# A fused four-layer transformer block: the 16x8-head attentions get a two-row float32r bias product, a written-out Newton root, and (fourth layer) straight-line code

**Trace summary.** How to read it: one execution, slowest core, us unless ns; L and a number is a source line. 1 busy time by engine, 2 the same in 40 slices (tenths; PEclk the granted TensorE clock), 3 DMA queues, 4 the chain that set the end, 5 groups by cost and what they waited for, 6 DMA issues and landing times. The chain is left out here.

```text
span 1879.6 us, 47573 instructions
## 1 busy us (share of the span) xinstructions
PE 1597.1 (85%) x14893; PEld 1275.7 (68%) x14893; DVE 1273.3 (68%) x3700; ACT 1044.8 (56%) x3515; POOL 878.7 (47%) x1004
## 2 busy tenths in 40 slices
PE   3884669999999994587499998899949899888999
PEld 1673448888888883577366666688936555556888
DVE  4787876666666664126488888766728899878555
ACT  2452127667767672354387786444437777763443
POOL 2675433333333332554466664333389888822220
PEclk8555559999999997799599999999968999999999
DMA  8441139990000001232000000000000000000000
GB/s 298 108 114 42 50 67 129 128 109 0 0 0 0 0 1 54 59 88 59 14 10 9 10 8 6 1 1 1 1 18 17 17 14 15 11 5 2 14 14 19
DMA packets 144735, 71.11 MB, mean 38 GB/s; under 512 B 62576, under 2 KB 135168, under 8 KB 144224
## 3 DMA queue, kind: packets, MB, share of 16 engines
q1 hardware_dynamic: 142112, 64.38, 17.3%
q0 software_dynamic: 2496, 5.13, 0.8%
HBM read 43.30 MB, written 26.18 MB: 37 GB/s over the span
## 5 line engine op out<-in xcount | busy, mean ns | idle before, releaser
L1331 ACT ACTIVATE a_prob<-psum,a_neg_max 128x128 f32<-128x128 f32 x1024 | 281.9, 423 | 36.3 <-DVE a_neg_max L1110 36.0
L955 ACT ACTIVATE a_prob<-psum,a_neg_max 128x128 f32<-128x128 f32 x512 | 180.8, 379 | 126.6 <-DVE a_neg_max L876 126.6
L1110 DVE TENSOR_REDUCE a_neg_max<-psum 128x4 f32<-128x512 f32 x256 | 164.1, 683 | 76.8 <-PE psum L1235 76.8
L1245 PE MATMUL psum<-ident,a_prob 128*128 128x128 f32 x1024 | 164.8, 285 | 35.0 <-DVE a_probT L1117 25.4
L932 POOL TENSOR_TENSOR a_prob<-a_prob,a_rden 128x512 f32<-128x512 f32 x128 | 130.3, 1036 | 124.7 <-DVE a_rden L914 124.7
L1079 POOL TENSOR_TENSOR a_qk_rstd<-a_qk_var,minus_half 128x32 f32<-128x32 f32 x32 | 173.9, 5435 | 29.6 <-DVE a_normed L1148 28.5
L1245 PEld LDWEIGHTS psum<-ident,a_prob 128*128 128x128 f32 x1024 | 114.7, 144 | 72.9 <-ACT a_prob L1331 34.9
L212 POOL TENSOR_TENSOR a_ln_rstd<-a_ln_var,minus_half 128x1 f32<-128x1 f32 x96 | 52.9, 551 | 219.7 <-DVE a_ln_var L207 219.7
L876 DVE TENSOR_REDUCE a_neg_max<-psum 128x4 f32<-128x512 f32 x128 | 82.5, 686 | 102.5 <-PE psum L791 98.9
L2075 DVE TENSOR_TENSOR mlp_wact<-mlp_act,mlp_choice 128x512 f32<-128x512 f32 x128 | 88.5, 692 | 92.4 <-PE psum L1877 91.9
L1915 ACT ACTIVATE mlp_sil<-psum 128x512 f32<-128x512 f32 x128 | 76.6, 598 | 117.7 <-DVE mlp_act L2068 88.0
(11 more groups left out here) (386 smaller groups left out, 4306.4 us busy)
## 6 DMA issues: line engine op xcount, KB each, us to landing
expert_rows<-a_zeros SPq DMA_DIRECT2D x16, 1088.0 KB, 15.2
m_mb<-running_max_rows SPq DMA_DIRECT2D x32, 256.0 KB, 3.4
f_w<-in_experts SPq DMA_DIRECT2D x64, 64.0 KB, 1.8
a_cv<-in_ctxT SPq DMA_DIRECT2D x64, 64.0 KB, 1.8
mlp_x_slot<-expert_rows SPq DMA_DIRECT2D x46, 64.5 KB, 1.9
mlp_w<-in_f_w1b SPq DMA_DIRECT2D x8, 258.0 KB, 4.3
X<-in_x SPq DMA_DIRECT2D x4, 512.0 KB, 6.3
ctxT<-in_ctxT SPq DMA_DIRECT2D x1, 2048.0 KB, 12.3
```

The costliest lines, as they stand in the source:

```text
L955: ins = nc.scalar.activation(prob[:, h, odd, i * P:(i + 1) * P], R.bank[2 + odd][:, i * P:(i + 1) * P], ACT.Exp, bias=neg_max[:, odd, i:i ...
L1110: V.tensor_reduce(neg_max[:, q, :], sc, AX.X, ALU.max, negate=True).then_inc(s["maxed"], 1)
L1245: mm = T.transpose(R.bank[TURN_BANK][:, i * P:(i + 1) * P], prob[:, d, q, i * P:(i + 1) * P], R.ident[:, :])
L1331: ins = nc.scalar.activation(prob[:, d, q, i * P:(i + 1) * P], R.bank[2 + q][:, i * P:(i + 1) * P], ACT.Exp, bias=neg_max[:, q, i:i + 1])
```

**Old kernel.**

| stretch of the span | PE busy | DVE busy | ACT busy | POOL busy | granted PE clock |
|---|---|---|---|---|---|
| 950 to 1160 (third layer's attention) | 199.14 | 180.00 | 167.26 | 128.94 | 1.00 |
| 1410 to 1640 (fourth layer's attention) | 208.84 | 203.31 | 177.73 | 200.36 | 0.98 |

**Task.**

```python
x = x + _L2_xattn_ref(_layernorm(x, axis=-1), ctx_1024, ...)   # third layer, bias bo
x = x + _L2_ffn_ref(_layernorm(x, axis=-1), ...)
x = x + _L3_xattn_ref(_layernorm(x, axis=-1), ctx_1024, ...)   # fourth layer
x = x + _L3_ffn_ref(_layernorm(x, axis=-1), ...)

# inside the fourth layer's attention, per head of q and of k (8 values):
mu = mean(x); var = mean(square(x - mu))
return (x - mu) * rsqrt(var + 1e-5) * ln_g + ln_b
# then softmax(q k^T * sqrt(8)) v, the heads side by side, @ Wp + bp
```

**Patch.** The bias product has a stationary operand of two rows of ones and a moving operand of two rows, the bias in float32r and what rounding left of it; both are float32r, prepared once by VectorE. In the fourth layer the power is an integer guess and three Newton steps, 13 GpSimd instructions in a chain, each waiting for the one before it; VectorE hands over half the variance. All five engines' loops of the fourth layer are written out (`head=B`), so `copy_x` is gone and the projection reads the sequence in place. The third layer keeps its loops.

```diff
+    HEAD = None if kind == 2 else B
...
+        two_ones, bo_high, bo_half = (m.sb(n, P, dt=F32R) for n in ("two_ones", "bo_high", "bo_half"))
...
-                def copy_x(u, d, g):
-                    wait(pool, s["q"], u - 1)
-                    T2(xs[:, d, :], row(R.XNT, u), R.ones[:, :], ALU.mult).then_inc(s["xs"], 1)
-
                 def qk_root(u, d, g):
+
                     pool.wait_ge(s["qk_var"], u + 1)
                     wait(pool, s["qkn"], u - 1)
-                    T2(qk_rstd[:, d, :], qk_var[:, d, :], R.minus_half[:, 0:32], ALU.pow).then_inc(s["qk_rstd"], 1)
+                    link = Chain(pool, s["root"], 12, u)
+                    half, y = qk_var[:, d, :], qk_rstd[:, d, :]
+                    link(nc.gpsimd.tensor_scalar(y.bitcast(I32), half.bitcast(I32), -0.5, float(0x5ef759df), ALU.mult,
+                                                 ALU.add))
+                    for step in range(3):
+                        link(T2(power[:, :], y, y, ALU.mult))
+                        link(T2(power[:, :], power[:, :], half, ALU.mult))
+                        link(nc.gpsimd.tensor_scalar(power[:, :], power[:, :], -1.0, 1.5, ALU.mult, ALU.add))
+                        ins = T2(y, y, power[:, :], ALU.mult)
+                        if step < 2:
+                            link(ins)
+                    ins.then_inc(s["qk_rstd"], 1)
...
-                    run_ticks(pool, B, 1, [(qk_root, 3), (mask_k, TQ + 1), (copy_x, 0), root])
+                    run_ticks(pool, B, 1, [(qk_root, 3), (mask_k, TQ + 1), root], head=B)
...
-                    V.tensor_scalar(qk_var[:, d, :], qk_var[:, d, :], 1.0 / HD ** 3, LN_EPS, ALU.mult, ALU.add) \
+                    V.tensor_scalar(qk_var[:, d, :], qk_var[:, d, :], 0.5 / HD ** 3, 0.5 * LN_EPS, ALU.mult, ALU.add) \
...
-                        (of_two(normalise_heads), S + 2)], body_units=4)
+                        (of_two(normalise_heads), S + 2)], head=B, body_units=4)
...
-                    pe.wait_ge(s["xs"], u + 1)
...
-                    T.matmul(R.bank[0][:, 0:P], xs[:, d, :], w_cen[:, 0:P], start=True, stop=True)
+                    T.matmul(R.bank[0][:, 0:P], R.XNT[:, u, :], w_cen[:, 0:P], start=True, stop=True)
...
-                    T.matmul(y_out, R.ones[0:1, :], W["bo"][0:1, :], start=True, stop=False)
+                    T.matmul(y_out, two_ones[0:2, :], bo_half[0:2, :], start=True, stop=False)
...
-                             (turn_prob(0), S)])
+                             (turn_prob(0), S)], head=HEAD)
...
-                        (of_two(evac_normed), TQ), (evac_centred, Q)], body_units=4)
+                        (of_two(evac_normed), TQ), (evac_centred, Q)], head=B, body_units=4)
```

More of the change, by code:

```diff
@@ L1006, in phase_narrow @@
         names = ("zeros ones q v qe ke ve scores maxed exped ptr ptc_act ptc_dve pv o_link o y res_link bias "
-                 "half xs centred raw qk_link qk_var qk_rstd qkn qkT kT").split()
+                 "half root centred raw qk_link qk_var qk_rstd qkn qkT kT bo").split()
         s = {n: m.sem(n) for n in names}
@@ L1016, in phase_narrow @@
             qT, kT, k_masked = m.sb("qT", 2, P), m.sb("kT", 2, P), m.sb("k_masked", 2, HQ, P)
-            ck, xs = m.sb("ck", 2, P), m.sb("xs", 2, P)
+            ck = m.sb("ck", 2, P)
+            power = m.sb("power", 32)
             w_sum, w_cen = m.sb("w_sum", 32), m.sb("w_cen", 2 * D)
@@ L1043, in load_v @@
                     sp.dma_start(cv[:, d, :], row(A["ctxT"], u)).then_inc(s_cv[d], 16)
-                run_ticks(sp, B, 1, [(load_k, 0), (load_v, S - 1)] if kind == 3 else [(load_v, 0)])
+                run_ticks(sp, B, 1, [(load_k, 0), (load_v, S - 1)] if kind == 3 else [(load_v, 0)], head=HEAD)
             @block.gpsimd
@@ L1170, in _ @@
                     V.tensor_scalar(W["gb"][:, 0:1], W["gb"][:, 0:1], 1.0 / HD, None, ALU.mult).then_inc(s["bias"], 1)
+                R.arrived(dve, f"l{kind}_bo")
+                V.tensor_scalar(two_ones[0:2, :], R.ones[0:2, :], 1.0, None, ALU.mult)
+                V.tensor_scalar(bo_high[0:2, :], W["bo"][0:2, :], 1.0, None, ALU.mult).then_inc(s["bo"], 1)
+                dve.wait_ge(s["bo"], 1)
+                V.tensor_tensor(bo_half[0:2, :], W["bo"][0:2, :], bo_high[0:2, :].bitcast(F32), ALU.subtract) \
+                    .then_inc(s["bo"], 1)
+                dve.wait_ge(s["bo"], 2)
+                V.tensor_scalar(bo_half[0:1, :], W["bo"][0:1, :], 1.0, None, ALU.mult).then_inc(s["bo"], 1)
                 dve.wait_ge(s["ones"], 2)
@@ L1284, in turn_norm @@
                     norm.transpose(pe, u, d)
-                for name in W["loaded"] + ("bo",):
+                for name in W["loaded"]:
                     R.arrived(pe, f"l{kind}_{name}")
+                pe.wait_ge(s["bo"], 3)
                 pe.wait_ge(s["ones"], 2)
```

**Effect.** New time over old: 0.9841, so faster.

The changed kernel takes 1848.11 us, the median of 4 runs (1846.17 to 1851.26), beside 1878.58 us for the kernel before: a ratio of 0.9841 (95% interval 0.983 to 0.9853). The profiled execution took 1849.31 us, its span is 1847.5 us, 32.1 us less than the span before.

What follows compares the result with a forecast made beforehand. GpSimd was taken to limit the fourth layer's attention while the pipeline fills, later VectorE and its handshake with the scores. Fill 9 us, later units 14 us and third-layer bias 6 us sum to 29 us: 1850 us, 8 in 10 between 1826 and 1870.

Steps and rivals of the forecast that it cites:

- The price of the chain: Fourth layer's attention, GpSimd: 13 instructions of 0.26 us and 12 links of about 0.1 us replace the power, 4.6 us.
- The rival in which a step with its link costs 0.6 us: Fourth layer's root: chain takes 7.8 us, GpSimd's unit grows 1.9 us in 32 units, about 1920 us; slower had chance 0.08.
- The fill: Fourth layer's attention while the pipeline fills: GpSimd is the limit, about 13 units at 0.7 us give 9 us.
- The steady units: Fourth layer's later units: spread ends earlier, normalisation mostly misses it; 0.75 us of 8.72 us in 18 units, 14 us.
- Loops and branches: Fourth layer's later units: loop registers and branches go, counted within the same 0.75 us a unit, without a size of their own.
- The bias product in the fourth layer: Fourth layer's attention, TensorE: product shrinks from 0.41 to 0.15 us, but TensorE then waits for VectorE's copy anyhow.
- The bias product in the third layer: Third layer's attention, where TensorE hardly waits: the shorter product saves perhaps 0.2 us in each of 32 units, 6 us.

**Why the prediction was right.**

The time was forecast at 1850 us, between 1826 and 1870, and came out at 1848.11 us (before 1878.58). The main cause is the one it named. In the kernel before, VectorE's layer normalisation started 0.12 us after GpSimd's key spread and was held for the whole of it: 1.23 us for an instruction that takes 0.34 us alone. VectorE has little slack in a unit of 8.757 us, so the pace carried the loss in every unit: the median normalisation shrank by 0.83 us and the unit by 0.91 us. The shorter root lets the spread end before the normalisation begins. Two runs show that this is the cause, and not one that came with it. With only the normalisation moved earlier in VectorE's list the kernel before took 1860.7 us and 7.902 us a unit, with the power and the loops left alone. With only the power put back the changed kernel fell back to 8.756 us a unit and 1869.84 us, with the collision back in its trace.

The Trainium skill describes such a hold: "SBUF — State Buffer", section "SBUF: two separate sides", has VectorE (in modes that use both ports, or with two SBUF inputs) and GpSimd share a pair of ports as an exclusive lock, which whichever starts first holds for the whole instruction. The trace agrees for the key spread (1.25 us beside 1.29 us, ending together). It doesn't agree for the power: a normalisation inside its 5.44 us took 0.34 us. There the measurement decides.

That the sum of 29 us met the measured gain of 30.5 us so closely is in part luck, since a term that was too small and one that was too large offset each other. Point by point:

- **The price of the chain.** It was estimated at 4.6 us, 13 steps of 0.26 us and 12 links of 0.1 us, the steps between a 128x4 and a 128x128 instruction of the same engine. Measured: 4.04 us, steps of 0.22 to 0.26 us, some 0.3 us from start to start. The steps add up to 3.1 us where 3.4 were reckoned, the links to about 0.9 where 1.2 were. The rival in which a step with its link costs 0.6 us and the chain takes 7.8 us never came near; its own terms, 1.9 us more in each of 32 units less 6 us for the bias, lead to about 1933 us and not to the 1920 us that it gave.
- **The fill.** 9 us were forecast while the pipeline fills and GpSimd is the limit, 0.7 us in each of 13 units; the stretch of the first eleven units lost 9.0 us. The equal number is luck. The first four units lost 6.2 us, 1.2 to 2.1 us each, which GpSimd's saved work (1.4 us by the root, 0.47 us by the copy) would explain; the next four lost 1.1 us together; the last two lost 1.8 us, as much as steady units do, for there the collision had begun. With only the normalisation moved and GpSimd's work unchanged the same stretch already fell from 81.9 to 78.1 us.
- **The steady units.** 0.75 us of 18 units, 14 us, were forecast; 0.907 us of 19 units, 17.2 us, were measured. This term was sized too small: the normalisation was expected to miss the spread mostly, and it missed it in every unit.
- **Loops and branches** were put into the same term as a help. They are worth almost nothing in the steady unit: 8.756 us without loops and 8.757 us with them, as long as the collision stood. With the collision gone, the Newton root in place of the power, in a kernel with four engines' loops and the column copy, ran at 7.922 us a unit, against 7.850 us for the whole change; loops and copy together thus cost at most 0.07 us a unit. So this part of the reason was wrong, though it carried little of the sum.
- **The bias product in the fourth layer** was held to be off the path, since TensorE waits for VectorE's copy there. With the float32 product put back the unit was 7.842 us, the same.
- **The bias product in the third layer** was forecast at 6 us, 0.2 us a unit, and is worth 4 to 5 us: that attention takes 266.2 us beside 270.6 us with the old product put back. The term that was mis-sized is what the new product holds: 0.25 us from its start to that of the next product, not 0.15; 0.16 us saved in 32 units is 5.1 us at most. From bias product to bias product a middle unit of that layer takes 7.54 to 7.55 us in all four kernels with the old product and 7.37 or 7.38 us in the two with the new one. In total time this isn't resolved (1850.77 us beside 1848.11, intervals overlap); the six traces carry it.

With the Newton root and GpSimd's written-out list alone the kernel took 1855.76 us; so three quarters of the gain need nothing else of the change. What stays open is why the power doesn't hold VectorE while the spread does. No run varied that.

**What to carry to other kernels.**

When an instruction is several times longer in one stage than elsewhere, look at what the other engines run at that very moment before thinking about occupancy. Here an order of stages cost 0.85 us a unit, and moving one entry of a list took 18 of the 30 us that the whole rewrite brought. And price a chain of short instructions by its neighbours of like shape, as done here; at 0.22 to 0.26 us a step, 13 steps (4.04 us) beat a single slow power (5.44 us).

**What the runs showed of the hardware.**

That GpSimd is busy doesn't yet hold VectorE: it depends on what GpSimd runs, and on what VectorE runs. The 1.28 us key spread held a normalisation to its end; the 5.44 us power didn't hold one that began 4.1 us into it. The kernel before shows both for one and the same small VectorE instruction, which scales the variances:

```profile
1388.40 5.42 POOL L1079 TENSOR_TENSOR a_qk_rstd<-a_qk_var,minus_half 128x32 f32<-128x32 f32 x1
1388.58 0.18 DVE L1141 TENSOR_SCALAR a_qk_var<-a_qk_var 128x32 f32<-128x32 f32 x1
...
1413.63 1.27 POOL L1084 TENSOR_TENSOR a_k_masked<-a_kT,head_of_quad 128x512 f32<-128x512 f32 x1
1413.83 1.11 DVE L1141 TENSOR_SCALAR a_qk_var<-a_qk_var 128x32 f32<-128x32 f32 x1
```

Begun 0.18 us into the power it took 0.18 us, begun 0.20 us into the spread it took 1.11 us and ended with it. Whether the power's operation or its 32 columns make the difference, no run separates. Other VectorE instructions run beside the spread unhindered: in the changed kernel 55 row maxima that began within it took 0.68 us each, and in the kernel with the normalisation moved 24 batch-norm statistics took 0.29 us each, both as elsewhere.

In the third layer the collision still stands in the changed kernel: 26 of its 32 normalisations begin within a 1.27 us key spread and take 0.42 to 0.74 us, the other six 0.35 us. No run moved them.

A plain memset holds too. In the changed kernel VectorE rounds the rows of ones for the bias product once in each layer; in the third layer this falls into GpSimd's 1.16 us memset, in the fourth it doesn't. The timeline of both places:

```profile
911.60 1.16 POOL L1055 MEMSET a_vals<- 128x1280 f32 x1 [7.31 <-POOLq L168]
911.75 1.08 DVE L1185 TENSOR_SCALAR a_two_ones<-ones 2x128 fp32r<-2x128 f32 x1
...
1366.96 1.16 POOL L1055 MEMSET a_vals<- 128x1280 f32 x1 [1.94 <-POOLq L168]
1368.24 0.25 DVE L1185 TENSOR_SCALAR a_two_ones<-ones 2x128 fp32r<-2x128 f32 x1
```

The same instruction on two partitions took 1.08 us against the 1.16 us memset and 0.25 us behind it, beside a second memset of only 0.23 us.
